# The last scan of a four-layer recurrent kernel: expert slots and tokens laid out by partition, transposes, step sizes and skip products moved to other tiles

**Profile.** How to read it: one execution, slowest core, us unless ns; L and a number is a source line. 1 busy time by engine, 2 the same in 40 slices (tenths; PEclk the granted TensorE clock), 3 DMA queues, 4 the chain that set the end, 5 groups by cost and what they waited for, 6 DMA issues and landing times.

```text
span 876.3 us, 13253 instructions
## 1 busy us (share of the span) xinstructions
PE 725.2 (83%) x4706; PEld 363.7 (42%) x4720; DVE 674.8 (77%) x1330; ACT 498.7 (57%) x726; POOL 381.2 (44%) x378
## 2 busy tenths in 40 slices
PE   6986886888878995878999989994875788878887
PEld 2333642433335772433444444441322344444444
DVE  3988378799845773687998933498897888989996
ACT  5796353777774552643666663558453364554464
POOL 0000205466653661510100000027997998999960
PEclk9997796899998995895999998987699899999999
DMA  9500000000025117300000000304538344545451
GB/s 358 237 1 0 4 0 1 1 20 31 21 77 157 44 39 235 90 1 1 3 2 2 3 1 1 120 15 149 171 134 215 121 161 161 179 163 190 140 169 48
DMA packets 41185, 75.97 MB, mean 87 GB/s; under 512 B 8431, under 2 KB 26296, under 8 KB 40096
## 3 DMA queue, kind: packets, MB, share of 16 engines
q1 hardware_dynamic: 36800, 67.41, 23.3%
q0 software_dynamic: 4320, 7.72, 2.7%
HBM read 59.28 MB, written 17.01 MB: 87 GB/s over the span
## 4 chain that ended last, share of the span: by engine, by line
PE 35%; DVE 28%; issue 14%; ACT 14%; POOL 4%; DMA 3%; SPq 1%; DVEq 0%; POOLq 0%; ACTq 0%
DVE arena L2028 5%; DVE band L2035 4%; DVE ttr_out L939 4%; DVE xq L939 3%; PE ps L749 3%; DVE arena L925 3%; POOL arena L2107 2%; PE ps L614 2%; PE ps L1367 2%; ACT ps L1914 2%; PE ps L295 2%; PE ps L727 2%; PE ps L708 1%; ACT arena L816 1%; DVE arena L908 1%
## 5 line engine op out<-in xcount | busy, mean ns | idle before, releaser
L2028 DVE TENSOR_TENSOR_SCAN arena<-ps,arena 128x1024 f32<-128x1024 f32 x64 | 146.6, 2291 | 22.0 <-ACT ps L1914 9.4
L816 ACT ACTIVATE arena<-ps 128x1024 f32<-128x1024 f32 x128 | 124.4, 1025 | 43.6 <-PE ps L738 27.0
L1914 ACT ACTIVATE ps<-arena,negA 128x1024 f32<-128x1024 f32 x64 | 71.5, 1117 | 101.3 <-DVE arena L2028 100.5
L1771 PE MATMUL ps<-band,w 128*128 128x512 f32 x256 | 122.7, 602 | 0.0
L925 DVE TENSOR_REDUCE arena<-ps 128x4 f32<-128x1024 f32 x64 | 76.1, 1218 | 12.2 <-PE ps L716 11.1
L2107 POOL TENSOR_TENSOR arena<-arena,gate 128x1024 f32<-128x1024 f32 x32 | 75.6, 2362 | 8.7 <-issue 5.7
L2035 DVE TENSOR_TENSOR band<-arena,ps 128x1024 f32<-128x1024 f32 x64 | 76.6, 1197 | 1.8 <-PE ps L1662 1.7
L993 POOL COPY arena<-arena 128x128 f32<-128x128 f32 x32 | 8.5, 295 | 158.1 <-PE ps L749 140.4
L2107 POOL TENSOR_TENSOR arena<-arena 128x1024 f32<-128x1024 f32 x32 | 75.1, 2363 | 4.1 <-DMA arena<-b_dram 2.4
L1662 PE MATMUL ps<-xq,sel 128*128 128x512 bf16 x115 | 36.6, 391 | 47.3 <-DVE band L2035 45.2
L749 PE MATMUL ps<-arena 128*32 128x256 f32 x1024 | 73.7, 409 | 1.3 <-ACT arena L816 1.2
(11 more groups left out here) (385 smaller groups left out, 1661.4 us busy)
## 6 DMA issues: line engine op xcount, KB each, us to landing
gate<-b_dram SPq DMA_DIRECT2D x32, 512.0 KB, 3.9
arena<-b_dram SPq DMA_DIRECT2D x32, 512.0 KB, 4.4
wf<-pack1f_dram SPq DMA_DIRECT2D x1, 3076.0 KB, 14.5
wf<-bias_rows SPq DMA_DIRECT2D x1, 3072.0 KB, 15.7
exp_in<-band SPq DMA_DIRECT2D x2, 1032.0 KB, 18.6
exp_out<-band SPq DMA_DIRECT2D x2, 1024.0 KB, 20.5
e_in<-band SPq DMA_DIRECT2D x2, 1024.0 KB, 25.6
arena<-e_out SPq DMA_DIRECT2D x4, 512.0 KB, 5.8
```

The costliest lines, as they stand in the source:

```text
L816: act.activation(probs[g % 2][:, 2 * pr:2 * pr + 2, :, :].rearrange("p h k n -> p (h k n)"), PAIRS[l][("S2", i, b)], ACT.Exp).then_inc(A[" ...
L1771: mm = pe.matmul(ps[:, j, :], ident, hc[i % 2][:, j * CH:(j + 1) * CH], start=False, stop=True, skip_group_check=True)
L1914: act.activation(dA_ps, dt3[:, cb, hf * HALF:(hf + 1) * HALF], ACT.Exp, scale=negA[:, cb * STATE + n:cb * STATE + n + 1]).then_inc(M["dA"], 1)
L2028: dve.tensor_tensor_scan(hst[i % 2], dA_ps, dbu[i % 4], 0.0, ALU.mult, ALU.add).then_inc(M["scan"], 1)
```

**Old kernel.**

- runs before the change: 872.53, 873.12 and 878.82 us; median 873.12 us
- profiled execution: 878.14 us, of which the span from first to last instruction is 876.3 us
- the tiles: VectorE's first scan begins at 613.95 us, its last at 858.12 us
- busy over the span: PE 725.2, DVE 674.8, ACT 498.7, POOL 381.2 us
- mean granted TensorE clock: 0.910 of full speed

**Computes.**

```python
x = x + s * g                        # after layers 0, 1, 2
xn = _layernorm(x, axis=-1)
# s: 256 channels, 16 states, sequences of 256 tokens
u, z = jnp.split(xn @ W_in, 2, axis=-1)
uc = silu(causal_conv(u))
dt_r, Bm, Cm = jnp.split(uc @ W_x, [16, 32], axis=-1)
dt = softplus(dt_r @ W_dt + b_dt)
h = exp(dt * A) * h + dt * u * Bm    # per token, state and channel
y = einsum('bdn,bn->bd', h, Cm) + u * D_param
s = (y * silu(z)) @ W_out
# g: top 2 of 8 experts; a token beyond an expert's first 256 is dropped there
expert_inputs = dispatch(xn, top2(xn @ hash_kernel))
out = gelu(expert_inputs @ expert_w1) @ expert_w2
g = silu(gates[0] * out[token, first] + gates[1] * out[token, second])
x = x + s * g
```

**Change tried.**

- **Layout.** Expert slots and token rows in DRAM are numbered so that the 16 rows of one partition lie side by side: row p*16 + t in place of t*128 + p. `xe` keeps the token number in its 129th column. One load of eight rows per partition is then one piece of 4,128 bytes, and the separate loads of the token numbers are gone. `exp_out` is read the same way, four rows of 512 bytes in one piece. Routing has two more small DVE instructions (L1967 and L1968 for L1947; five for four behind the sums of the slots).
- **Loads.** They are issued in two halves, at tiles 18 and 19, ahead of those tiles' B rows.
- **Copies.** POOL adds the first half behind its multiplication of tile 17, the second behind that of 18; PE transposes two groups each at tiles 14 and 15; ACT copies out at tiles 17 and 18.
- **Indices.** DVE makes the scatter indices at tile 18 straight from column 128 of `xe`, one copy at a time: two pairs of instructions in place of one.
- **Step sizes.** POOL's sums move to tiles 22 and 30, the products to 24 and 33. The split into bf16 parts is shared: ACT makes the casts at tiles 15, 16, 23 and 24, POOL the two subtractions for each group at tiles 20, 21, 26 and 27.
- **Skip.** PE writes the skip products ahead of the wait for the weighed state and ahead of `c_row`.

```diff
+        xe = [t.rearrange("p (t d) -> p t d", d=ROW) for t in halves_xe]
...
@@ l3_pe @@
-                if XE_SLOT <= i < XE_SLOT + NCH:
-                    to_features(i - XE_SLOT)
+                if XE_SLOT <= i < XE_SLOT + NCH // 2:
+                    to_features(2 * (i - XE_SLOT))
+                    to_features(2 * (i - XE_SLOT) + 1)
...
             for i, (hf, n, cb) in enumerate(TILES3):
+                if n == 0:
+                    if i:
+                        pe.wait_ge(M["yz"], i // STATE)
+                    skip(hf, cb)
                 pe.wait_ge(M["hc"], i + 1)
...
                     c_row(*TILES3[i + 1][0:2])
-                if n == 0:
-                    if i:
-                        pe.wait_ge(M["yz"], i // STATE)
-                    skip(hf, cb)
@@ l3_act @@
+            def split_high(c):
+                act.wait_ge(M["dtr"], c + 1)
+                act.activation(chunk(bc_parts, c)[0:32, :], dtr_of(c)[0:32, :], ACT.Copy).then_inc(ROWS3["split"], 1)
...
             def late_sizes(i):
+                if i in (15, 16):
+                    split_high(i - 13)
+                elif i in (23, 24):
+                    split_mid(i - 21)
@@ l3_dve @@
                 if i == UP_SLOT:
-                    dve.wait_ge(M["xe_in"], 64)
-                    step(dve.tensor_scalar(slot, dest, 0.0, 2.0 * TOK, ALU.is_equal, ALU.mult))
-                    dve.scalar_tensor_tensor(idx_g, dest, -1.0, slot, ALU.add, ALU.add).then_inc(M["idx"], 1)
+                    for h in range(2):
+                        dve.wait_ge(*ROWS3.at("xe_in%d" % h, 32))
+                    for k in range(2):
+                        ids = xe[k][:, :, P]
+                        step(dve.tensor_scalar(slot[:, k, :], ids, 0.0, 2.0 * TOK, ALU.is_equal, ALU.mult))
+                        ins = dve.scalar_tensor_tensor(idx_g[:, k, :], ids, -1.0, slot[:, k, :], ALU.add, ALU.add)
+                    ins.then_inc(M["idx"], 1)
@@ l3_pool @@
-                if i in (13, 18):
-                    q = 2 + (i - 13) // 5
+                if i in (22, 30):
+                    q = 2 + (i - 22) // 8
...
-                elif i in (15, 20):
-                    q = 2 + (i - 15) // 5
+                elif i in (24, 33):
+                    q = 2 + (i - 24) // 9
...
-                if 20 <= i < 30:
-                    split_rows(2 + (i - 20) // 5, (i - 20) % 5, i + 1)
-                if i in (XE_SLOT + 2, XE_SLOT + 3):
+                elif i in (20, 21):
+                    split_low(i - 18, 0, i + 1)
+                elif i in (26, 27):
+                    split_low(i - 24, 1, i + 1)
+                if i in (XE_SLOT + 3, XE_SLOT + 4):
@@ l3_sync @@
-                if m == XE_SLOT + 2:
-                    sp_.wait_ge(M["scat"], 16 * 2 * NT)
+                if m in (18, 19):
+                    h = m - 18
+                    if h == 0:
+                        sp_.wait_ge(M["scat"], 16 * 2 * NT)
                     for k in range(2):
-                        rows = exp_in[k].rearrange("(t p) d -> p t d", p=P)
-                        sp_.dma_start(xe[k], rows[:, :, 0:P]).then_inc(M["xe_in"], 16)
-                        sp_.dma_start(r3k["dest"][:, k, :].unsqueeze(2), rows[:, :, P:ROW], allow_slow_non_contiguous=True).then_inc(M["xe_in"], 16)
+                        rows = exp_in[k].rearrange("(p t) d -> p t d", t=NT)
+                        part = slice(h * NT // 2, (h + 1) * NT // 2)
+                        sp_.dma_start(xe[k][:, part, :], rows[:, part, :]).then_inc(ROWS3["xe_in%d" % h], 16)
```

More of the change, by code:

```diff
@@ L100, in build @@
         gate = sb("gate", [P, TOK])
-        s_sb = sb("s_sb", [P, TOK])
+        s_sb = sb("s_sb", [P, TOK + NT])
         w0 = sb("w0", [P, N0])
@@ L1504, in build, with split_of @@
         bc_parts = xq
+        def split_of(t, c):
+            return t[32 * (c % 2):32 * (c % 2) + 32, :]
         def dtr_of(c):
@@ L1550, in build @@
         ew1_sb = wf[:, 0:E3 * HB3 * P]
-        xe = [t.rearrange("p (t d) -> p t d", d=P) for t in (wf[:, E3 * HB3 * P:E3 * HB3 * P + SLOTS], s_sb[:, :])]
+        halves_xe = (wf[:, E3 * HB3 * P:E3 * HB3 * P + NT * ROW], s_sb[:, :])
+        xe = [t.rearrange("p (t d) -> p t d", d=ROW) for t in halves_xe]
         xe_t = xn
@@ L1559, in build @@
         dg = [sb("dg%d" % i, [P, P])[:, :] for i in range(4)]
-        yk = xe
+        yk = [t[:, 0:TOK].rearrange("p (t d) -> p t d", d=P) for t in halves_xe]
         g_raw = xn
@@ L1674, in to_features @@
                 for t in range(4 * c, 4 * c + 4):
-                    mm = pe.transpose(ps[:, 2 + c % 2, (t % 4) * P:(t % 4 + 1) * P], xe[0][:, t, :], ident)
+                    mm = pe.transpose(ps[:, 2 + c % 2, (t % 4) * P:(t % 4 + 1) * P], xe[0][:, t, 0:P], ident)
                 mm.then_inc(M["xe_ps"], 1)
@@ L1881, in experts @@
             def experts(i):
-                if XE_SLOT + 2 <= i < XE_SLOT + 2 + NCH:
-                    c = i - XE_SLOT - 2
-                    act.wait_ge(M["xe_ps"], c + 1)
-                    act.activation(chunk(xe_t, c), ps[:, 2 + c % 2, :], ACT.Copy).then_inc(M["xe_t"], 1)
+                if XE_SLOT + 3 <= i < XE_SLOT + 3 + NCH // 2:
+                    for c in (2 * (i - XE_SLOT - 3), 2 * (i - XE_SLOT - 3) + 1):
+                        act.wait_ge(M["xe_ps"], c + 1)
+                        act.activation(chunk(xe_t, c), ps[:, 2 + c % 2, :], ACT.Copy).then_inc(M["xe_t"], 1)
                 e, at = (i - UP_SLOT) // UP_STEP, (i - UP_SLOT) % UP_STEP
@@ L1946, in l3_dve @@
             dve.memset(bc_parts[96:128, :], 0.0).then_inc(M["consts"], 1)
-            step(dve.tensor_copy(x_nat[:, :, P:ROW], W3("token").unsqueeze(2)))
+            first = W3("token")[:, 0:1].broadcast_to([P, NT])
+            step(dve.scalar_tensor_tensor(r31["m1"], first, 16.0 * P - 1.0, W3("token"), ALU.mult, ALU.add))
+            step(dve.tensor_scalar(x_nat[:, :, P], r31["m1"], 1.0 / P, 1.0 - NT, ALU.mult, ALU.add))
             dve.memset(dtr[0], 0.0)
@@ L1985, in l3_dve @@
             step(dve.tensor_scalar(ok, slot, float(CAP), None, ALU.is_le))
-            step(dve.tensor_scalar(slot, ok, -2.0 * SLOTS, 2.0 * SLOTS, ALU.mult, ALU.add))
+            step(dve.scalar_tensor_tensor(dest, slot, NT * P - 1.0, dest, ALU.mult, ALU.add))
+            step(dve.tensor_scalar(slot, slot, float(P), -P * (NT * P - 1.0), ALU.is_gt, ALU.mult))
             step(dve.tensor_tensor(slot, slot, dest, ALU.add))
-            dve.tensor_copy(idx_s, slot).then_inc(M["idx"], 1)
+            dve.tensor_scalar(idx_s, slot, 1.0 - NT * P, 1.0 / P, ALU.add, ALU.mult).then_inc(M["idx"], 1)
             taps(1, 0, 1)
@@ L2071, in l3_pool, with split_low @@
                 dispatch(n)
-            def split_rows(c, part, behind):
-                hi, rows = chunk(bc_parts, c), dtr_of(c)[0:32, :]
+            def split_low(c, part, behind):
+                hi = chunk(bc_parts, c)
                 pool.wait_ge(M["dbu"], behind)
                 if part == 0:
-                    pool.wait_ge(M["dtr"], c + 1)
-                    pool.tensor_copy(hi[0:32, :], rows).then_inc(M["pool_step"], 1)
-                elif part == 1:
-                    pool.tensor_tensor(bc_lo[0:32, :], rows, hi[0:32, :], ALU.subtract).then_inc(M["pool_step"], 1)
-                elif part == 2:
-                    pool.tensor_copy(bc_mid2[0:32, :], bc_lo[0:32, :]).then_inc(M["pool_step"], 1)
-                elif part == 3:
-                    pool.tensor_copy(hi[32:64, :], bc_mid2[0:32, :]).then_inc(M["pool_step"], 1)
-                else:
-                    pool.tensor_tensor(hi[64:96, :], bc_lo[0:32, :], bc_mid2[0:32, :], ALU.subtract).then_inc(M["bc_pool"], 1)
+                    pool.wait_ge(*ROWS3.at("split", c - 1))
+                    pool.tensor_tensor(split_of(bc_lo, c), dtr_of(c)[0:32, :], hi[0:32, :], ALU.subtract).then_inc(M["pool_step"], 1)
+                    pool.wait_ge(M["pool_step"], c - 1)
+                else:
+                    pool.wait_ge(*ROWS3.at("split", 2 * c))
+                    pool.tensor_tensor(hi[64:96, :], split_of(bc_lo, c), split_of(bc_mid2, c), ALU.subtract).then_inc(M["bc_pool"], 1)
                     pool.wait_ge(M["bc_pool"], c - 1)
-                if part < 4:
-                    pool.wait_ge(M["pool_step"], 2 + 4 * (c - 2) + part + 1)
             def scatter(e):
```

23 lines of the change are left out of this document (14 added, 9 removed).

**After the run.** The kernel now needs 0.88% less time.

The kernel after the change took 869.53 us (median of 13 runs, 861.62 to 872.49). The kernel before, in runs of the same kind, took 875.76 us (13 runs, 869.28 to 878.82). The ratio estimated from all runs is 0.9912, with a 95% interval of 0.9888 to 0.9937 (the two medians alone give 0.9929): faster by 0.9%, and clear of no change, though by less than the 1% that the forecast took as the least that can be told. The profiled execution took 868.45 us with a span of 866.6 us and a granted clock of 0.919 (before: 878.14, 876.3, 0.910).

The account below looks back on a forecast made before the run. VectorE's scans, 3.53 us apart over 64 tiles, were taken as the bound there. Terms -6.35 - 1.66 + 0.3 + 4.7 = -3.0 us took the median 873.12 to 870.1 us; 8-in-10 range 863.5 to 872.8.

Parts of the forecast that it names:

- loads, sums, transposes: Tiles 16 to 18: VectorE's waits of 4.10, 1.35 and 0.90 us for late products and transposes all go, -6.35 us.
- skip products ahead: TensorE, tile 0: skip products fill idle time, so the weighings of tiles 2 and 3 stop waiting, -1.66 us.
- step sizes, splits: POOL, tiles 20 to 33: the moved work fits, done at 734.8 before scan 33 at 739.2, 0 us.
- routing: Layer 3's routing: two more small DVE instructions of 0.18 us delay what follows, +0.3 us, bounds 0 and 0.45.
- index instructions: VectorE before scan 19: four small instructions each held until POOL's current one ends, 7.4 us for 2.76, +4.7 us; chance 0.48.
- The walk of POOL's queue: POOL, tile 14 onward: instruction times laid end to end, tiles 14 to 17 ending at 668.16, first sums at 670.60.
- 2.7 us to spare at tile 16: Scan 16: nothing waits for POOL, whose product was said to be ready 2.7 us early.
- just fits: TensorE, tile 1: c_row ends at 623.1, just before its weighing is due at 623.5.
- rival of two holds: Before scan 19: strided one-input instructions don't wait, only two are held, -0.1 us, kernel 865.3 us; chance 0.13.

Follow-up runs that it names:

- long rows alone: Kernel before with only the new layout and four long-row loads, still ahead of tile 16's B row; 878.0 us, first scan to last 242.34 us.
- order alone: Kernel after with the old short rows and separate token loads, all ahead of tile 18's B row; 868.83 us, first scan to last 238.10 us.
- splits one tile earlier: Kernel after with POOL's first two splits at tiles 19 and 20 instead of 20 and 21; 871.99 us, first scan to last 238.74 us.
- step sizes at their old tiles: Kernel after with POOL's step sizes and their products back at tiles 13, 15, 18 and 20; 876.21 us, first scan to last 242.21 us.
- long rows and skip: Kernel before with the new layout, its long-row loads and the skip products ahead of c_row; 876.71 us, first scan to last 242.91 us.
- without the skip: Kernel after with the skip products behind c_row again; 875.32 us, first scan to last 241.46 us.
- the skip alone: Kernel before with only the skip products moved ahead of c_row, run twice; 874.23 and 878.63 us, first scan to last 245.91 and 244.67 us.

**Why the prediction was right or wrong.**

**The time was met, the change was not.** Forecast were 870.1 us, as -3.0 us from 873.12; measured are 869.53 us, but the kernel before has a median of 875.76 over 13 runs, so the difference of the medians is -6.2 us, and -7.5 in the tiles. The three runs shown first lay low. Two errors of opposite sign, the base by 2.6 us and the index term by 4.5, pull against each other. That 870.1 lies within 0.6 us of 869.53 is therefore luck; the terms, not the total, say what was understood.

| term | forecast, us | measured, us | from |
|---|---|---|---|
| loads, sums, transposes | -6.35 | -6.10 | intervals 16 to 18 |
| skip products ahead | -1.66 | -1.90 | intervals 4, 5 |
| step sizes, splits | 0 | 0 | no wait for POOL left |
| routing | +0.3 | +0.15 | ahead of the first scan |
| index instructions | +4.7 | +0.23 | interval 19 |
| not forecast | | +0.36 - 0.17 | intervals 25, 33 |

**Loads, sums and transposes: right.** SP's loads take 0.32 to 0.43 us each, the first sums start without a wait at 666.10. The walk of POOL's queue, moved by the 2.15 us by which all starts earlier, gave 668.16 - 2.15 = 666.01. Two of the long-row loads land in 5.6 us and two in 7.0 by the medians, somewhat above the 5 to 6 taken, with room to spare. The "2.7 us to spare at tile 16" are a slip: they set the end of tile 17's product (668.16) against scan 16 (670.86); by the same walk tile 16's product is done at 665.85, 5.0 us ahead. What the text did not separate, the runs do: the long rows alone empty the wait at 16 but leave 0.96 us at 17, the order alone empties both but leaves the gating 3.9 us late.

**Skip products: right in size, wrong as an independent term.** It was reckoned with skip products of 3.62 us and a `c_row` of 1.03, which "just fits"; with the clock that rose among them they took 2.64 and 0.60. With everything else as after, the edit is worth 1.81 us at tiles 2 and 3. Alone in before, or with the long rows alone, it is worth nothing: it only brings the scans earlier to a product whose time POOL's scatters and SP's loads set. The prediction added the terms; it got the sum right because the other part removes that limit.

**Step sizes and splits: right, and less free than it sounds.** Nothing waits for POOL at tiles 29 to 34. Put back, the step sizes cost 5.55 us.

**The index instructions: the step that failed.** The text said of POOL "It is not idle once. The first index instruction waits for 683.7, the second for 684.95, the third for 687.3, the fourth for 689.65". The moments were right: less 2.15 us, the instructions were to begin at 680.25 and began at 680.11; POOL's ends were to be 681.55 and 682.80 and were 681.66 and 682.93. The first end released the first instruction, as forecast. But the second then ran in 0.18 us instead of being caught again, and so did the fourth, so that two were held and not four. In the prediction's sum this is the term of +4.7 for four waits (4.64 by its own times), which measured +0.23. The runs show the missing part: whether the next one is caught depends on whether POOL's next instruction has begun by then. Two multiplications in a row overlap in the rows by some 0.04 us (684.37 against 684.41 in the run with the splits one tile earlier), and VectorE is caught for another 2.3 us. Ahead of and behind a split there is a pause of 0.07 to 0.09 us, for by the code the split waits for the multiplication just ahead of it, and POOL then waits for the split; an instruction of VectorE that follows within it, some 0.04 us behind its predecessor's end, runs free. The prediction allowed "0.1 around it" for a split, and did not see that VectorE slips through that 0.1. Its rival of two holds had the number of holds, for another reason: strided instructions with one input were said not to wait, and just these waited. The rule was put to the test with the splits one tile earlier, where it foretold the catch.

The Trainium skill ("SBUF — State Buffer", section "Who interferes with whom") says that whichever of two contending instructions issues first has the shared ports for its whole length, and the other blocks. The runs agree for each held instruction by itself: it ends 0.02 to 0.05 us behind POOL's, strided ones with one input among them (1.58, 1.12, 2.32 us). Who was first can't be read from the rows to the last hundredths: with the step sizes at their old tiles the third index instruction, begun at 689.76, ran in 0.16 us beside a split that begins at 689.75.

How often it happens is then a matter of tenths of a microsecond. The block took 0.95 us (two instructions, order alone), 2.76 (two, before), and with the same four instructions 2.99 (after), 3.2 (step sizes at their old tiles), 5.17 (splits one tile earlier), 5.3 (long rows and skip), 5.6 (without the skip) and 6.1 (long rows alone). The kernel after repeated its pattern to 0.02 us, the one with the skip alone to 0.23; but an edit that moves VectorE against POOL by a microsecond can draw a new one.

**What stays open.** The interval before scan 25 is 0.35 or 0.36 us too long in all seven profiles of kernels with four index instructions on VectorE and in none with two or none. The wait is put down to ScalarE, but its dA was finished 0.45 us earlier (ScalarE's, then VectorE's timeline of after):

```profile
704.26 1.12 ACT L1933 ACTIVATE ps<-arena,negA 128x1024 f32<-128x1024 f32 x1 [0.69 <-DVE arena L2050]
```

```profile
705.83 2.29 DVE L2050 TENSOR_TENSOR_SCAN arena<-ps,arena 128x1024 f32<-128x1024 f32 x1 [0.48 <-ACT ps L1933]
```

Neither ScalarE's casts nor POOL's product explain it, and no run was made to find what does. Nor is it settled why the B row of tile 16 came 0.5 to 1.7 us later in all three runs with the skip ahead of unmoved loads.

**What to carry to other kernels.**

Small VectorE instructions on SBUF beside a busy POOL can each cost what is left of POOL's instruction, not their own length; how many are held hangs on POOL's pauses of under 0.1 us, so such a term is forecast as a range, or taken off by giving the work to the engine that uses its result (here 0.6 us on POOL for 3 us on the engine that sets the end). Waits at different places don't add up where a later one is set by a queue that doesn't move with the first: ask of each gain whether the next wait moves along. And before adding terms to a median of three runs, look at how far such medians scatter; the tiles here repeat to 0.1 us, and to about 1.2 where a scan waits for a late transfer, while run times spread over 10.

**What was not expected of the hardware.**

- A two-input instruction on 16 strided elements runs in 0.18 us if it begins in a pause of POOL of 0.07 us, and in 2.26 us if POOL's next instruction has begun 0.1 us earlier (after, and splits one tile earlier).
- The same B row, behind short-row loads, landed 6.5, 6.8 and 7.8 us after its issue in three runs (before, and the skip alone twice).
- With the skip products in TensorE's idle 2.61 us of tile 0, its granted clock stood at 1.00 from 618 us on; before, with the idle time, at 0.50 up to 624 us.
